# Values of two heads as half-width products, and scores by quarters of the array, in a two-layer perceiver kernel

## The chip, the cores and the metric

The kernel runs on one core of one Trainium2 chip. The number that counts is the device time of one execution in microseconds (us). Five engines work side by side on a core: TensorE (PE, with PEld for its weight loads), VectorE (DVE), ScalarE (ACT), GpSimd (POOL) and SyncE (SP), which here issues the DMAs. They are tied together by semaphores alone: an engine runs its own list of instructions in order, and a `wait_ge` stops it until the semaphore has the value.

TensorE multiplies a stationary operand (`lhsT`, at most 128 partitions by 128 columns, loaded by LDWEIGHTS) by a moving one (at most 512 columns, streamed by MATMUL). The partitions are what is summed over, and the stationary columns become the partitions of the result in PSUM. PSUM is used here as eight banks of 512 f32 columns.

## The reference, cut to what matters

Sixteen batches of 64 latent rows of width 256 (`x`) pass two layers. Each has a cross attention to a context of 1024 rows, a self attention and a feed-forward part. Three places matter here.

```
# layer 0, cross attention (16 heads of 64), scores over 1024 context rows
v = einsum('bsd,dhe->bshe', ctx, Wv) + bv
out = einsum('bqhd,hde->bqe', softmax(q k / 8) v, Wo) + bo

# layer 1, cross attention (8 heads of 64), 1024 context rows and 64 latent rows
out = (softmax(q k / 8) v) @ Wo

# layer 1, self attention (16 heads of 64) within the 64 rows of a batch
raw = einsum('bshe,bthe->bsth', Q, K / 8)
A = gelu(softmax(raw) V);  x = x + X + A @ Wpost      # X: the normalized rows
```

The kernel multiplies the softmax weights by the context rows first and by `Wv` afterwards, which gives the same sums: (weights x context) x Wv. The first factor is a head's average of the context, 256 numbers for each of 64 query rows.

## The kernel before, in words

A tile t (0 to 7) is 128 rows: two batches of 64. Heads go in pairs, since two heads of 64 fill 128 partitions.

**Layer 0's cross attention** takes 64 steps q = 8t + n. A step is one batch and four heads (two pairs). For each pair the function `scores` makes 128 x 1024 scores in f32r with three passes over high and low parts, VectorE finds each row's maximum (`peak`, L952 to L959), ScalarE takes the exponential, VectorE divides, TensorE transposes the weights (L1793), ScalarE and VectorE copy them out as high and low parts (`probT1`), and `average` (L1810) multiplies them by the context into bank U. VectorE copies U to `u1` (L979).

Then `values(q)` multiplies `u1` by `Wv1` (L1820). For a pair its operands are 128 stationary columns of `Wv1` (two heads of 64) and 128 moving columns (the averages of the same two heads, 64 rows each), and each is summed over two halves of the 256 context features. So each head's weights meet both heads' averages, and of the 128 x 128 result only the two 64 x 64 blocks on the diagonal are wanted. VectorE's `values` (L989) takes those out with one operation for a head, adds the bias and writes `attn1`. Once in eight steps `outputs(t)` (L1827) multiplies `attn1` by `Wo1`, right behind `values`; VectorE adds the result to `x`.

**Layer 1's cross attention** has 64 steps as well (batch and pair of heads), and half as many calls of `average4` (L2095) and `values4` (L2104), one for two steps, with the same form and the same diagonal blocks, copied by VectorE's `values4` (L1391) to `attn4`; `outputs4` (L2111) comes once in eight steps.

**Layer 1's self attention** of tile t - 1 runs inside the steps of tile t. `scores5` (L2144) is its part here. For one pair of heads and one batch the stationary operand is 128 columns of `qz5`, where the queries of that batch stand beside zeros (so that rows of the other batch get nothing), and the moving operand is `k_bd5`, where the keys of the two heads stand as a block diagonal with zeros. The two batches are summed into the same 128 x 128 block. VectorE's `peak5` (L1443, L1445) subtracts the row maxima and writes `sm5`.

The order of work is written out by hand: four long functions, one an engine, each with a loop over t and n in which the calls stand in the order in which they are to run. On TensorE each of the calls mentioned waits by semaphore for its inputs and gives a count when it is done.

Of the kernel before, what the change touches and what calls it, by code (L numbers as in the profile page):

```python
# [14 lines left out]
P = 128  # L15
# [859 lines left out]
def vector_program(dve, k):  # L875
# [508 lines left out]
    def values4(s):  # L1384
# [4 lines left out]
        for h in range(2):  # L1389
            r = slice(h * S, (h + 1) * S)  # L1390
            dve.tensor_copy(k.attn4[r, first:first + 2, b * S:(b + 1) * S],  # L1391
                            U[r, 0:2 * P].rearrange("p (r n) -> p r n", r=2)[:, :, r]).then_inc(k.v4_at, 1)
# [47 lines left out]
    def peak5(t, at=2):  # L1440
# [4 lines left out]
        dve.tensor_tensor(k.sm5[:, :, :, :].rearrange("p m h k -> p (m h) k"), ps,  # L1445
                          k.top5[:, :].unsqueeze(2).broadcast_to([P, 2 * M5, S]), ALU.subtract).then_inc(k.v5_sub, 1)
# [271 lines left out]
def tensor_program(pe, k):  # L1718
# [79 lines left out]
    def average(q):  # L1798
        b = q // 4 % 2
        pe.wait_ge(k.v1_PTlow, 2 * (2 * q + 2))  # L1800
        if q:
            pe.wait_ge(k.v1_at, 2 * q)
# [11 lines left out]
    def values(q):  # L1814
        s = q % 4
        pe.wait_ge(k.v1_u, q + 1)
        for pr in range(2):
            pair = 2 * s + pr
            for kk in range(KD):
                m = pe.matmul(U[:, pr * P:(pr + 1) * P], k.Wv1[:, kk, pair * P:(pair + 1) * P],  # L1820
                              k.u1[:, kk, pr * P:(pr + 1) * P], start=kk == 0, stop=kk == KD - 1)
        m.then_inc(k.p1_OB, 1)

    def outputs(t):
        pe.wait_ge(k.v1_at, 2 * (8 * t + 8))
# [252 lines left out]
    def average4(s, kk):  # L2078
        t, b = s // 4, s // 2
        if kk == 0:  # L2080
            pe.wait_ge(k.v4_PT, 2 * (2 * s + 2))
            pe.wait_ge(k.a4_PT, 2 * s + 2)
            if s:
                pe.wait_ge(k.v4_at, 2 * s)
# [13 lines left out]
    def values4(s):  # L2098
        first = 2 * (s % 2)
        pe.wait_ge(k.a4_u, 2 * s + 2)  # L2100
        for pr in range(2):
            pair = first + pr
            for kk in range(KD):
                m = pe.matmul(U[:, pr * P:(pr + 1) * P], k.w_v4[:, kk, pair * P:(pair + 1) * P],  # L2104
                              k.u4[:, kk, pr * P:(pr + 1) * P], start=kk == 0, stop=kk == KD - 1)
        m.then_inc(k.p4_V, 1)

    def outputs4(t):
        pe.wait_ge(k.v4_at, 2 * (4 * t + 4))
# [30 lines left out]
    def scores5(t, ps=TP):  # L2140
        pe.wait_ge(k.a5_qkv, 3 * t + 2)
        for pair in range(M5):
# [353 lines left out]
```

## Time and profile before

| | us |
|---|---|
| median of 3 runs | 2305.87 (2305.36 to 2307.93) |
| the profiled execution | 2304.99 |
| its span in the trace | 2303.7 |
| TensorE busy | 2217.6 |
| VectorE busy | 1531.8 |
| ScalarE busy | 822.4 |
| GpSimd busy | 611.7 |

The span is the time from the first instruction to the last. Busy time is the sum of the stretches in which an engine has something in work. TensorE's products overlap: the next one starts while the results of the one before still come out. A product's own duration is therefore longer than its share of the time, and what it costs is the distance from its start to the next start. A f32 product leaves two records in the trace, an f32r product or a transpose one.

The three long stretches of the run are the layer 0 stage (up to some 1160 us), the layer 1 stage (up to some 2150 us), and the routed feed-forward part at the end.

### The profile page before, as it was taken

The page shows a single profiled execution, that of the slowest core. Times are in us where ns is not written, and L with a number is a line of the kernel's source. Part 1 is how long each engine was busy: PE and PEld are TensorE (multiplying, and loading weights), DVE is VectorE, ACT ScalarE, POOL GpSimd, SP SyncE. Part 2 cuts the span into 40 slices and gives each one's busy share as a digit, 9 for nine tenths or more (in the row PEclk, how much of TensorE's full clock was granted, in tenths as well). Part 3 has the DMA queues.
Part 4 walks back from the last instruction along what each step waited for, and adds up shares of the span by engine and source line. Part 5 has one row for each costly group of instructions (what it writes and reads, how often), then busy time and mean ns, then how long its engine had stood idle before and what let it go on. Part 6 is the DMA issues. An engine that isn't in the chain of part 4 may idle for free.

```text
span 2303.7 us, 34313 instructions
## 1 busy us (share of the span) xinstructions
PE 2217.6 (96%) x13424; PEld 1885.4 (82%) x13424; DVE 1531.8 (66%) x3114; ACT 822.4 (36%) x1448; POOL 611.7 (27%) x508
## 2 busy tenths in 40 slices
PE   6999999999999999999979999999999999999999
PEld 5988988889888998889857777777777777777778
DVE  6877767676676776767766766575766666666432
ACT  2334333353433434334432433333333333333320
POOL 5333123341233422232132322222222222220000
PEclk8999999999999999999989999999999999999999
DMA  6110101101011010111222122212121212121233
GB/s 220 38 37 19 37 19 38 38 19 38 19 38 37 19 38 19 38 38 38 85 92 74 55 66 65 72 56 92 56 92 55 81 58 66 54 74 37 91 123 127
DMA packets 95776, 135.65 MB, mean 59 GB/s; under 512 B 7360, under 2 KB 81024, under 8 KB 95616
## 3 DMA queue, kind: packets, MB, share of 16 engines
q1 hardware_dynamic: 95040, 132.91, 18.3%
q8 instruction: 108, 1.77, 0.3%
q10 hardware_dynamic: 576, 0.54, 0.1%
q14 instruction: 52, 0.43, 0.1%
HBM read 132.26 MB, written 1.18 MB: 58 GB/s over the span
## 4 chain that ended last, share of the span: by engine, by line
PE 84%; DVE 12%; ACT 2%; issue 2%; DMA 0%; ACTq 0%; DVEq 0%
PE bank L1810 14%; PE bank L1783 14%; PE bank L2095 10%; PE bank L2063 9%; PE bank L2048 6%; PE bank L1793 4%; PE bank L2121 3%; PE bank L2074 2%; PE bank L1756 2%; PE bank L1820 2%; DVE ctx_buf L1176 1%; PE bank L1745 1%; PE bank L1827 1%; PE bank L2144 1%; PE bank L2394 1%
## 5 line engine op out<-in xcount | busy, mean ns | idle before, releaser
L585 ACT ACTIVATE probT_high<-bank 128x512 fp32r<-128x512 f32 x256 | 139.2, 596 | 461.6 <-PE bank L1793 461.6
L1810 PE MATMUL bank<-probT_high,ctx_high 128*128 128x256 f32 x1024 | 295.8, 289 | 1.6 <-DVE probT_low L972 1.6
L1810 PE MATMUL bank<-probT_high,ctx_low 128*128 128x256 f32 x1024 | 288.2, 281 | 0.0
L1810 PE MATMUL bank<-probT_low,ctx_high 128*128 128x256 f32 x1024 | 288.1, 281 | 0.0
L443 POOL TENSOR_TENSOR ctx_high<-ctx_raw,ones 128x512 fp32r<-128x512 f32 x64 | 72.8, 1138 | 714.5 <-DVE stats_c L890 714.5
L2095 PE MATMUL bank<-probT,ctx_buf 128*128 128x256 f32 x1024 | 236.3, 384 | 4.5 <-issue 2.9
L2063 PE MATMUL bank<-kcs,q_bd 128*128 128x512 f32 x512 | 232.4, 597 | 1.4 <-DVE kcs L1353 1.4
L510 POOL TENSOR_TENSOR ctxT_low<-xn,ctxT_high 128x512 fp32r<-128x512 f32 x64 | 86.6, 1385 | 521.2 <-ACT ctxT_high L686 521.2
L2095 PEld LDWEIGHTS bank<-probT,ctx_buf 128*128 128x128 f32 x1024 | 193.7, 192 | 38.0 <-issue 6.4
L1783 PE MATMUL bank<-ctxT_high,qp_high 128*128 128x512 f32 x512 | 213.6, 417 | 5.2 <-DVE qp_low L918 5.2
L952 DVE TENSOR_REDUCE mx<-bank 128x1 f32<-128x1024 f32 x128 | 156.3, 1221 | 76.7 <-PE bank L1783 76.3
L1353 DVE SCALAR_TENSOR_TENSOR kcs<-bank,kbias,rope 128x512 f32<-128x512 f32 x256 | 179.5, 743 | 36.3 <-PE bank L2048 35.5
L1783 PE MATMUL bank<-ctxT_high,qp_low 128*128 128x512 f32 x512 | 201.8, 394 | 0.0
L1783 PE MATMUL bank<-ctxT_low,qp_high 128*128 128x512 f32 x512 | 201.1, 393 | 0.0
L1810 PEld LDWEIGHTS bank<-probT_high,ctx_high 128*128 128x128 f32 x1024 | 193.0, 188 | 3.7 <-DVE probT_low L972 2.0
L1810 PEld LDWEIGHTS bank<-probT_low,ctx_high 128*128 128x128 f32 x1024 | 193.0, 188 | 1.7 <-issue 1.7
L1810 PEld LDWEIGHTS bank<-probT_high,ctx_low 128*128 128x128 f32 x1024 | 192.7, 188 | 0.0
L709 ACT ACTIVATE prob<-bank,few 128x1024 f32<-128x1024 f32 x64 | 71.5, 1116 | 332.8 <-DVE few L1363 332.8
L972 DVE TENSOR_TENSOR probT_low<-bank,probT_high 128x512 fp32r<-128x512 f32 x256 | 164.6, 685 | 33.6 <-ACT probT_high L585 32.3
L2063 PEld LDWEIGHTS bank<-kcs,q_bd 128*128 128x128 f32 x512 | 93.2, 192 | 94.8 <-issue 94.6
L577 ACT ACTIVATE prob<-bank,nb 128x1024 f32<-128x1024 f32 x128 | 143.2, 1118 | 68.3 <-DVE nb L959 67.9
L1793 PE MATMUL bank<-ident,prob 128*128 128x128 f32 x1024 | 134.3, 274 | 5.8 <-DVE qp_low L918 3.5
(326 smaller groups left out, 4560.5 us busy)
## 6 DMA issues: line engine op xcount, KB each, us to landing
ctxT_raw<-in_ctx_T SPq DMA_DIRECT2D x16, 1024.0 KB, 5.0
ctx_raw<-in_ctx SPq DMA_DIRECT2D x16, 1024.0 KB, 5.7
xn<-in_ctx_T SPq DMA_DIRECT2D x16, 1024.0 KB, 4.9
big<-stats_rows SPq DMA_DIRECT2D x64, 256.0 KB, 5.9
ctx_buf<-in_ctx SPq DMA_DIRECT2D x16, 1024.0 KB, 5.4
big<-in_L_attn_Wq SPq DMA_DIRECT2D x8, 1024.0 KB, 4.9
big<-in_L_ffn_W SPq DMA_DIRECT2D x8, 1024.0 KB, 7.5
big<-in_L_attn_Wpost SPq DMA_DIRECT2D x7, 1024.0 KB, 5.4
```

The costliest lines, as they stand in the source:

```text
L510: pool.tensor_tensor(k.ctxT_hl4[1][:, kk, cols], k.stage4[:, kk, cols], k.ctxT_hl4[0][:, kk, cols], ALU.subtract).then_inc(k.g_cT, 1)
L577: act.activation(k.prob1[pr][:, :], k.banks[pr][:, :], ACT.Exp, bias=k.nb1[pr][:, 0:1], scale=SCALE1, accum_out=k.rs1[pr][:, 0:1]).then_in ...
L585: act.activation(k.probT1[0][:, hf * 4:(hf + 1) * 4, pr * P:(pr + 1) * P], TP[hf].rearrange("p (c q) -> p c q", c=4), ACT.Copy).then_inc(k ...
L952: dve.tensor_reduce(k.mx1[pr][:, :], k.banks[pr][:, :], AX.X, ALU.max).then_inc(own.sem, 1)
L972: dve.tensor_tensor(k.probT1[1][at], TP[hf].rearrange("p (c q) -> p c q", c=4), k.probT1[0][at], ALU.subtract).then_inc(k.v1_PTlow, 1)
L1353: m = dve.scalar_tensor_tensor(k.kcs4[:, part, cols], KPS[:, cols], k.kbias4[:, m_:m_ + 1], k.rope4[:, part, cols], ALU.add, ALU.mult)
L1783: m = pe.matmul(k.banks[pr][:, cols], k.qp1[q % 2][a][:, kk, pr * P:(pr + 1) * P], k.ctxT_hl[b][c][:, kk, cols], start=kk == 0 and a + c == 0,
L1793: m = pe.transpose(TP[c // 4][:, (c % 4) * P:(c % 4 + 1) * P], k.prob1[pr][:, c * P:(c + 1) * P], ident[:, :])
L1810: m = pe.matmul(U[:, kk * 2 * P:(kk + 1) * 2 * P], k.ctx_hl[b][a][:, c, kk * P:(kk + 1) * P], k.probT1[p][:, c, :], start=c == 0 and a + p ...
L2048: m = pe.matmul(KPS[:, cols], k.w_k4_hl[w][:, kk, m_ * P:(m_ + 1) * P], k.ctxT_hl4[c][:, kk, cols], start=kk == 0 and w + c == 0, stop=kk ...
L2063: pe.matmul(SPS[:, cols], k.q_bd4[:, part, m_, b % 2, :], k.kcs4[:, part, cols], start=part == 0, stop=part == 1)
L2095: m = pe.matmul(U[:, kk * 2 * P:(kk + 1) * 2 * P], src, k.probT4[s % 2][:, c, :], start=c == 0, stop=c == KC)
```

## The change: one product for each head

In `values` and `values4` each head gets products of its own. The stationary operand is that head's 64 columns of the weights, the moving one its 64 columns of averages, and the result goes to the partitions 0 to 63 for the first head of a pair and 64 to 127 for the second, in the same 64 columns of the bank. The unwanted blocks are no longer computed, and the two wanted ones lie one above the other, so one VectorE operation on 128 partitions takes both out. The semaphores `v1_at` and `v4_at` count half as far.

In `scores5` a product now has 64 partitions, 64 stationary columns and 64 moving ones: the head chooses the rows of the array (its half of the partitions of `qz5` and `k_bd5`) and the bank, the batch chooses the columns of the array and with them the partitions of the result. The zeros of both operands are left out, and nothing is summed over two products. Since a head now has a bank of its own, the scores lie in the order (head, pair), and the subtraction in `peak5` reads them in that order.

```diff
-        for h in range(2):
-            r = slice(h * S, (h + 1) * S)
-            bias = k.bv1[r, 2 * s:2 * s + 2].unsqueeze(2).broadcast_to([S, 2, S])
-            dve.tensor_tensor(k.attn1[r, 2 * s:2 * s + 2, b * S:(b + 1) * S],
-                              U[r, 0:2 * P].rearrange("p (r n) -> p r n", r=2)[:, :, r], bias,
-                              ALU.add).then_inc(k.v1_at, 1)
+        bias = k.bv1[:, 2 * s:2 * s + 2].unsqueeze(2).broadcast_to([P, 2, S])
+        dve.tensor_tensor(k.attn1[:, 2 * s:2 * s + 2, b * S:(b + 1) * S],
+                          U[:, 0:2 * S].rearrange("p (r n) -> p r n", r=2), bias, ALU.add).then_inc(k.v1_at, 1)
...
-            dve.tensor_copy(k.attn4[r, first:first + 2, b * S:(b + 1) * S],
-                            U[r, 0:2 * P].rearrange("p (r n) -> p r n", r=2)[:, :, r]).then_inc(k.v4_at, 1)
+        dve.tensor_copy(k.attn4[:, first:first + 2, b * S:(b + 1) * S],
+                        U[:, 0:2 * S].rearrange("p (r n) -> p r n", r=2)).then_inc(k.v4_at, 1)
...
-        dve.tensor_tensor(k.sm5[:, :, :, :].rearrange("p m h k -> p (m h) k"), ps,
-                          k.top5[:, :].unsqueeze(2).broadcast_to([P, 2 * M5, S]), ALU.subtract).then_inc(k.v5_sub, 1)
+        top = k.top5[:, :].rearrange("p (h m) -> p h m", h=2).unsqueeze(3).broadcast_to([P, 2, M5, S])
+        dve.tensor_tensor(k.sm5[:, :, :, :].rearrange("p m h k -> p h m k"), ps.rearrange("p (h m) k -> p h m k", h=2), top,
+                          ALU.subtract).then_inc(k.v5_sub, 1)
...
         for pr in range(2):
-            pair = 2 * s + pr
             for kk in range(KD):
-                m = pe.matmul(U[:, pr * P:(pr + 1) * P], k.Wv1[:, kk, pair * P:(pair + 1) * P],
-                              k.u1[:, kk, pr * P:(pr + 1) * P], start=kk == 0, stop=kk == KD - 1)
+                for h in range(2):
+                    at = (2 * s + pr) * P + h * S
+                    m = pe.matmul(U[h * S:(h + 1) * S, pr * S:(pr + 1) * S], k.Wv1[:, kk, at:at + S],
+                                  k.u1[:, kk, pr * P + h * S:pr * P + (h + 1) * S], start=kk == 0, stop=kk == KD - 1)
         m.then_inc(k.p1_OB, 1)
...
         for pair in range(M5):
-            for b in range(BT):
-                m = pe.matmul(ps[pair // 4][:, pair % 4 * P:(pair % 4 + 1) * P], k.qz5[:, pair, b * S:b * S + P],
-                              k.k_bd5[:, pair, b, :, :], start=b == 0, stop=b == BT - 1)
+            for h in range(2):
+                r = slice(h * S, (h + 1) * S)
+                for b in range(BT):
+                    m = pe.matmul(ps[h][b * S:(b + 1) * S, pair * S:(pair + 1) * S], k.qz5[r, pair, 2 * b * S:(2 * b + 1) * S],
+                                  k.k_bd5[r, pair, b, h, :], start=True, stop=True)
         m.then_inc(k.p5_S, 1)
```

`values4` on TensorE changes as `values` does, with `w_v4` and `u4`.

The calls keep their places; what changes is what a call issues. This is TensorE's list at a step of layer 0 before: the end of the scores of the next step (L1783), the values (L1820), the transposes (L1793). A row has the line, the operation, result and operands, stationary columns x moving columns, and how many.

```order
L1783 MATMUL bank<-ctxT_high,qp_1_high 128x512
L1783 MATMUL bank<-ctxT_low,qp_1_high 128x512
L1783 MATMUL bank<-ctxT_high,qp_1_low 128x512
L1820 MATMUL bank<-u,big 128x128 x4
L1793 MATMUL bank<-ident,prob_1 128x128 x8
```

And the same place after, where the lines have moved up by two to four (L1783 is L1779, L1820 is L1818, L1793 is L1789):

```order
L1779 MATMUL bank<-ctxT_high,qp_1_high 128x512
L1779 MATMUL bank<-ctxT_low,qp_1_high 128x512
L1779 MATMUL bank<-ctxT_high,qp_1_low 128x512
L1818 MATMUL bank<-u,big 64x64 x8
L1789 MATMUL bank<-ident,prob_1 128x128 x8
```

Four wide products have become eight narrow ones, between the same neighbours. On TensorE in layer 1, the scores of the self attention stand between the scores of the cross attention (L2063, L2067) and its next keys (L2048). Before:

```order
L2063 MATMUL bank<-kcs,q_bd 128x512 x4
L2067 MATMUL bank<-kl,q_bd 128x64
L2144 MATMUL bank<-k_bd,qz 128x128 x16
L2048 MATMUL bank<-ctxT_high,w_k_high 128x512
L2048 MATMUL bank<-ctxT_low,w_k_high 128x512
```

And after:

```order
L2061 MATMUL bank<-kcs,q_bd 128x512 x4
L2065 MATMUL bank<-kl,q_bd 128x64
L2146 MATMUL bank<-k_bd,qz 64x64 x32
L2046 MATMUL bank<-ctxT_high,w_k_high 128x512
L2046 MATMUL bank<-ctxT_low,w_k_high 128x512
```

Sixteen products of 128 x 128 have become 32 of 64 x 64 at the same place.

## Rows read from the trace of the kernel before

**Rows 1.** The page: busy time by engine, and the chain that ended last.
```profile
PE 2217.6 (96%) x13424; PEld 1885.4 (82%) x13424; DVE 1531.8 (66%) x3114; ACT 822.4 (36%) x1448; POOL 611.7 (27%) x508
...
PE 84%; DVE 12%; ACT 2%; issue 2%; DMA 0%; ACTq 0%; DVEq 0%
```
**Rows 2.** Windows of two stages: stretch, length, busy time by engine, PEclk, DMA.
```profile
60.00:1150.00 1090.00, 1068.19 (x7423) 978.08 (x7422) 778.39 (x1589) 442.49 (x715) 321.55 (x268) 1.00 0.11 34
1250.00:2140.00 890.00, 876.57 (x4461) 677.12 (x4460) 588.07 (x1160) 301.36 (x593) 215.66 (x163) 1.00 0.21 64
```
**Rows 3.** TensorE's waits: line, what it waited for, us in all, times, longest.
```profile
PE bank L1827 <- DVE attn L989: 9.8, 7, 1.4
...
PE bank L2111 <- DVE attn L1391: 4.9, 7, 0.7
```
**Rows 4.** Timeline of TensorE, a values visit of layer 0: start, us, instructions.
```profile
510.46 0.39 PE L1783 MATMUL bank<-ctxT_high,qp_low 128*128 128x512 f32 x1
510.69 1.05 PE L1820 MATMUL bank<-u,big 128*128 128x128 f32 x8
511.58 0.82 PE L1793 MATMUL bank<-ident,prob 128*128 128x128 f32 x6
```
**Rows 5.** Groups by line and form, TensorE: busy us, mean ns of one.
```profile
L1820 PE MATMUL bank<-u,big 128*128 128x128 f32 x512 | 67.6, 275 | 1.3 <-DVE u L979 1.3
...
L2161 PE MATMUL bank<-smT,vbd 128*128 128x64 f32 x256 | 29.6, 274 | 0.5 <-issue 0.5
...
L1768 PE MATMUL bank<-wqbk,xT 128*64 128x16 f32 x64 | 5.1, 212 | 0.0
```
**Rows 6.** Timeline of TensorE, one block of the self attention's scores.
```profile
1368.24 3.79 PE L2144 MATMUL bank<-k_bd,qz 128*128 128x128 f32 x32
1371.79 0.47 PE L2048 MATMUL bank<-ctxT_high,w_k_high 128*128 128x512 f32 x1
```
**Rows 7.** Timeline of TensorE, a values visit of layer 1 and what follows.
```profile
1411.24 0.33 PE L2067 MATMUL bank<-kl,q_bd 128*128 128x64 f32 x2
1411.41 1.11 PE L2104 MATMUL bank<-u,w_v 128*128 128x128 f32 x8
1412.36 3.68 PE L2161 MATMUL bank<-smT,vbd 128*128 128x64 f32 x32
```
**Rows 8.** Timeline of TensorE around the block L1768.
```profile
950.22 0.28 PE L1810 MATMUL bank<-probT_low,ctx_high 128*128 128x256 f32 x1
950.34 0.28 PE L1810 MATMUL bank<-probT_high,ctx_low 128*128 128x256 f32 x1
950.55 0.64 PE L1768 MATMUL bank<-wqbk,xT 128*64 128x16 f32 x8
951.12 1.09 PE L1793 MATMUL bank<-ident,prob 128*128 128x128 f32 x8
951.97 0.47 PE L1783 MATMUL bank<-ctxT_high,qp_high 128*128 128x512 f32 x1
```
**Rows 9.** Timeline of VectorE and TensorE ahead of an output product of layer 0.
```profile
168.58 1.23 DVE L952 TENSOR_REDUCE mx<-bank 128x1 f32<-128x1024 f32 x1 [1.27 <-PE bank L1783]
...
170.16 0.60 DVE L989 TENSOR_TENSOR attn<-bank,bv 64x128 f32<-64x128 f32 x2
...
170.82 0.92 PE L1827 MATMUL bank<-big,attn 128*128 128x256 f32 x3 [1.39 <-DVE attn L989]
```
**Rows 10.** Groups by line and form, VectorE.
```profile
L989 DVE TENSOR_TENSOR attn<-bank,bv 64x128 f32<-64x128 f32 x128 | 36.8, 287 | 3.3 <-PE bank L1820 1.2
L883 DVE COPY xT<-bank 128x256 f32<-128x256 f32 x48 | 19.8, 417 | 18.2 <-PE bank L1724 13.5 <-PE bank L2304 4.6
L1437 DVE COPY vbd<-bank 64x256 f32<-64x256 f32 x32 | 13.3, 417 | 8.4 <-PE bank L2136 8.1
```
**Rows 11.** Two windows at the start of layer 1, one behind the other.
```profile
1238.00:1241.40 3.40, 2.18 (x18) 2.19 (x19) 3.33 (x8) 1.12 (x5) 0.00 (x0) 1.00 0.00 0
1241.40:1244.80 3.40, 3.40 (x10) 2.69 (x9) 1.45 (x7) 0.00 (x0) 0.00 (x0) 0.50 0.00 0
```

More of the change, by code:

```diff
@@ L1388, in values4 @@
             dve.wait_ge(k.p4_out, t)
-        for h in range(2):
-            r = slice(h * S, (h + 1) * S)
-            dve.tensor_copy(k.attn4[r, first:first + 2, b * S:(b + 1) * S],
-                            U[r, 0:2 * P].rearrange("p (r n) -> p r n", r=2)[:, :, r]).then_inc(k.v4_at, 1)
+        dve.tensor_copy(k.attn4[:, first:first + 2, b * S:(b + 1) * S],
+                        U[:, 0:2 * S].rearrange("p (r n) -> p r n", r=2)).then_inc(k.v4_at, 1)
     def outputs4(t):
@@ L1801, in average @@
         if q:
-            pe.wait_ge(k.v1_at, 2 * q)
+            pe.wait_ge(k.v1_at, q)
         if q % 8 == 0 and q:
@@ L1817, in values @@
         for pr in range(2):
-            pair = 2 * s + pr
             for kk in range(KD):
-                m = pe.matmul(U[:, pr * P:(pr + 1) * P], k.Wv1[:, kk, pair * P:(pair + 1) * P],
-                              k.u1[:, kk, pr * P:(pr + 1) * P], start=kk == 0, stop=kk == KD - 1)
+                for h in range(2):
+                    at = (2 * s + pr) * P + h * S
+                    m = pe.matmul(U[h * S:(h + 1) * S, pr * S:(pr + 1) * S], k.Wv1[:, kk, at:at + S],
+                                  k.u1[:, kk, pr * P + h * S:pr * P + (h + 1) * S], start=kk == 0, stop=kk == KD - 1)
         m.then_inc(k.p1_OB, 1)
     def outputs(t):
-        pe.wait_ge(k.v1_at, 2 * (8 * t + 8))
+        pe.wait_ge(k.v1_at, 8 * t + 8)
         for mm in range(M1):
@@ L2083, in average4 @@
             if s:
-                pe.wait_ge(k.v4_at, 2 * s)
+                pe.wait_ge(k.v4_at, s)
             if s % 4 == 0:
@@ L2101, in values4 @@
         for pr in range(2):
-            pair = first + pr
             for kk in range(KD):
-                m = pe.matmul(U[:, pr * P:(pr + 1) * P], k.w_v4[:, kk, pair * P:(pair + 1) * P],
-                              k.u4[:, kk, pr * P:(pr + 1) * P], start=kk == 0, stop=kk == KD - 1)
+                for h in range(2):
+                    at = (first + pr) * P + h * S
+                    m = pe.matmul(U[h * S:(h + 1) * S, pr * S:(pr + 1) * S], k.w_v4[:, kk, at:at + S],
+                                  k.u4[:, kk, pr * P + h * S:pr * P + (h + 1) * S], start=kk == 0, stop=kk == KD - 1)
         m.then_inc(k.p4_V, 1)
     def outputs4(t):
-        pe.wait_ge(k.v4_at, 2 * (4 * t + 4))
+        pe.wait_ge(k.v4_at, 4 * t + 4)
         for m_ in range(M4):
@@ L2142, in scores5 @@
         for pair in range(M5):
-            for b in range(BT):
-                m = pe.matmul(ps[pair // 4][:, pair % 4 * P:(pair % 4 + 1) * P], k.qz5[:, pair, b * S:b * S + P],
-                              k.k_bd5[:, pair, b, :, :], start=b == 0, stop=b == BT - 1)
+            for h in range(2):
+                r = slice(h * S, (h + 1) * S)
+                for b in range(BT):
+                    m = pe.matmul(ps[h][b * S:(b + 1) * S, pair * S:(pair + 1) * S], k.qz5[r, pair, 2 * b * S:(2 * b + 1) * S],
+                                  k.k_bd5[r, pair, b, h, :], start=True, stop=True)
         m.then_inc(k.p5_S, 1)
```

## The prediction, made before the changed kernel ran

> **What bounds the kernel now.** I read the busy shares and the chain of waits first [rows 1]: TensorE is busy 96% of the 2303.7 us span and 84% of the chain that ends last is its own work. The windows of the two long stages say the same more sharply [rows 2]: 1068.2 of 1090 us in the cross attention of layer 0 and 876.6 of 890 us in layer 1, both at a granted clock of 1.00 (2.4 GHz). What TensorE waits for there is small, and part of it stands beside this change [rows 3]: seven waits of 9.8 us in all for `attn1` (L989) and seven of 4.9 us for `attn4` (L1391). So a nanosecond on TensorE is a nanosecond of the kernel nearly everywhere, and one on VectorE only at those output products. Then I looked for the pace of single products, since the change turns each wide one into two narrow ones.
>
> **How a pace is read.** A timeline row joins n products of a line; its length, less the length of its last product, over n - 1 is the distance from start to start. In [rows 4] L1820 takes 1.05 us for 8 records of 0.275 us each (form row in [rows 5]): (1.05 - 0.275)/7 = 0.111 us. Each written f32 product leaves two records (L1820: 64 visits x 4 products, 512 records). The scores at L2144: (3.79 - 0.275)/31 = 0.113 us [rows 6]. L2161, whose moving side is only 64 wide, has the same pace, (3.68 - 0.274)/31 = 0.110 us [rows 7]; so at 128 stationary columns halving the moving side alone buys nothing, and what sets the pace there is the weight load.
>
> **Values, what goes and what comes.** A visit now is 4 products, 8 records. After, it is 8 products with 64 stationary columns and 64 moving ones, 16 records, half of them to the upper and half to the lower partitions of the bank. The multiply work halves, the number of records doubles. No row shows 64 by 64. The nearest is the product of the queries with the bias, L1768: 64 stationary columns, 16 moving, 8 records in a row [rows 8]: (0.64 - 0.21)/7 = 0.061 us, call it 0.06. A moving side of 64 streams in about 0.055 us (the pair L2067 in [rows 7]: 0.33 long, last record up to 0.275), no more than that, so I take 0.06 per record: 16 records cost 0.96 us, where the 8 old ones cost 8 x 0.111 = 0.89. Already the narrow form doesn't win.
>
> To this comes what [rows 8] show at both edges of the L1768 block. Ahead of it, the last L1810 starts at 950.34 and the first L1768 at 950.55, 0.21 apart, where L1810 products stand 0.12 apart: +0.09. Behind it, the last L1768 starts at 950.55 + 0.43 = 950.98 and L1793 at 951.12: 0.14 instead of 0.06, +0.08; and L1793's own eight take (1.09 - 0.27)/7 = 0.117 apart where 0.109 is its pace in the visit of [rows 4] ((0.82 - 0.27)/5 = 0.110), +0.05 in all. Between full-width lines no such gap stands: L1783 to L1820 is 0.23, the pace of L1783 itself [rows 4]. I read it as a price for going to the half-width array and back, about 0.22 us a visit. If only the way there or only the way back cost something behind a 512-wide product, about 0.1 us of it would go, and if neither did, all 0.22. From above: a wait for the whole length of the 0.39 us record ahead of it [rows 4] would put the first narrow product 0.16 behind its usual place in layer 0 instead of 0.09, 64 x 0.07 = +4.5 us.
>
> One visit of layer 0, from the first L1820 to the start of L1793: now 511.58 - 510.69 = 0.89 us. After: 0.09 + 15 x 0.06 + 0.14 + 0.05 = 1.18. So +0.29 us, 56 times (the 8 visits that are followed by the output product apart): **+16.2 us**.
> One visit of layer 1 [rows 7]: the last of L2067's pair starts at 1411.30, L2104 at 1411.41, the next line at 1412.36: 1.06 us. After: 0.06 of stream, 0.09, 0.90, 0.14, 0.05 = 1.24. So +0.18, 24 times: **+4.3 us**.
>
> **The output visits.** In layer 0 VectorE is late, not TensorE [rows 9]: it reduces the maxima from 168.58, reaches `attn1` at 170.16, and L1827 starts at 170.82. The longer values end under that. One of the two VectorE operations goes. An operation on 64 partitions lasts as long as one on 128 (L1437 and L883 both 417 ns at 256 elements), so one of 287 ns stays and one goes [rows 10]: 8 x -0.29 = **-2.3 us**. In layer 1 TensorE waits for the copy directly: 8 x (+0.11 for the longer product block, its way back hidden in the wait) and 8 x -0.29: **-1.4 us**. The other 80 operations saved on VectorE (23 us) are no bound: they and TensorE's own delay can only eat into its small remaining waits (22 us idle of 1090 and 13 of 890 [rows 2], the output products' 15 among them); I take **-1.5 us** for both.
>
> **Scores of layer 1's self attention.** Now 32 records, 3.55 us from the first L2144 to L2048 [rows 6], 8 times. After: 64 records on quarters of the array. At the same 0.06: 63 x 0.06 + 0.14 + 0.05 + 0.04 (the way there, behind a 64-wide product as in layer 1's visit) = 4.01. **+0.46 x 8 = +3.7 us.** The bound above is a product that loads and streams in turn, 0.06 + 0.055 = 0.115 per record; the bound below is 0.03, the smallest distance of two starts in these rows (L1793's last at 951.94, L1783 at 951.97). The subtraction that reads the new order of heads (L1445) moves the same 1024 elements in the same runs of 64, 0; its price if wrong would be 8 short waits beside other TensorE work, as VectorE waits there.
>
> **Sum.** 16.2 + 4.3 - 2.3 - 1.4 - 1.5 + 3.7 = +19.0 us on the profiled execution of 2304.99 us (span 2303.7 and 1.3 around it), that is 2324. The median of the runs shown is 0.9 higher; I predict 2325.
>
> **Rival 1, the quarters and halves run side by side (faster).** If loading and streaming in one part of the array overlap those in another, records follow at 0.03. A layer 0 visit is then 0.09 + 15 x 0.03 + 0.19 = 0.73, -0.16 x 56 = -9.0; layer 1 0.79, -0.27 x 24 = -6.5; output visits -2.3 and 8 x (-0.34 - 0.29) = -5.0; scores 63 x 0.03 + 0.23 = 2.12, -1.43 x 8 = -11.4. Sum -34: 2272. It decides at a pace below 0.04, where a values visit breaks even. For it: all L1768 records go to one half, so the trace never tries two. Against it: every full-width f32 line here moves at its load, and the loads of two halves read the same partitions. The Trainium skill speaks for it in TensorE: Matmul & The Clock Gate, Part 3 (Measured speedup vs the span model): three column tiles ran 2.38 times and four row tiles 3.07 times as fast as one by one, with 512 moving columns. No row of this trace has such a form.
> **Rival 2, only the scores overlap (still slower).** Their two halves of rows load from different partitions. Between 0.03 and 0.06 per record: 63 x 0.045 + 0.23 = 3.07, -0.48 x 8 = -3.9 instead of +3.7: 2317.
> **Rival 3, load and stream in turn (much slower).** 0.115 per record when the halves alternate: visits 0.09 + 15 x 0.115 + 0.19 = 2.0, +1.1 x 88 = +98, scores +3.9 x 8 = +31: about 2430. Against it: L1768 already loads 64 columns at each 0.06 while the one before is in work. The Trainium skill has a rule that would make it so for the values: TensorE: Matmul & The Clock Gate, Part 3 (The mechanism), lets a load pass under running products only where the row group differs. The trace contradicts it as far as it goes, by the 0.061 of L1768 and the 0.111 of L1820, both of one row group.
> **Rival 4, the clock.** A block of 3.8 us on a quarter of the array may let the granted clock fall to 0.50 (1.2 GHz). That has been seen after a window with 2.18 of 3.40 us busy, for 3.4 us [rows 11]; 3.4 us at half speed lose 1.7, x 8 = +14: 2339. Against: the averages L2161 move only 64 columns and the clock of their whole stage is 1.00 [rows 2, 7].
>
> **How the numbers follow.** Forecast 0.56, rival 1 0.19, rival 2 0.12, rival 4 0.08, rival 3 0.05. A measurement of this kernel tells about 0.2% (4.6 us) from no change. Rival 1 is half the time only partly there, and then may land within 0.2%: faster 0.17, same 0.07, slower 0.76. The range leaves out rival 3 and the deeper half of rival 1: 2290 to 2341. The forecast alone is good for 2313 to 2334: 0.055 to 0.065 per record is 96 x 15 x 0.005 = 7 us each way, and the edges' bound above is 4.5.
>
> **What would show it.** In the changed profile: L1818 and its twin in layer 1 with 64*64 forms, 1024 and 512 records, about 0.06 apart, and 0.3 us from the last L1783 start to the first of them; TensorE's busy time up by some 20 us; waits of the output products shorter by 0.3 us each; scores blocks of 4 us. Starts 0.03 apart prove rival 1, 0.115 rival 3, a granted clock of 0.5 behind the scores rival 4. The forecast is wrong if the edges cost nothing next to a 512-wide product (then the sum is about 0 instead of +19), or if alternating halves changes the pace in either direction.

## The result and the profile after

The changed kernel takes 2265.43 us (median of 4 runs, 2263.7 to 2268.74), the kernel before 2305.61 (4 runs on the same chip): the ratio is 0.983, 95% interval 0.9813 to 0.9846. It is 40 us faster. The forecast was 2325, 19 us slower, with the range 2290 to 2341. The sign is wrong. The time lies below the range, and also below the 2272 of rival 1, whose mechanism is the one that the runs show.

The page of the changed kernel, busy time and chain, against [rows 1]:

```profile
PE 2180.2 (96%) x14448; PEld 1824.0 (81%) x14448; DVE 1497.2 (66%) x3018; ACT 823.4 (36%) x1448; POOL 612.2 (27%) x508
...
PE 86%; DVE 10%; ACT 2%; issue 2%; ACTq 0%; DVEq 0%
```

TensorE has 1024 records more and 37 us less of busy time. It still bounds the kernel. VectorE is busy 35 us less; the chain leans on it for 10% instead of 12%.

Two of the changed groups, TensorE by line and form (busy us, mean ns of one), against [rows 5]. L1818 was L1820, L2146 was L2144 (and L2103, further below, was L2104):

```profile
L1818 PE MATMUL bank<-u,big 128*64 128x64 f32 x1024 | 43.9, 228 | 1.2 <-DVE u L979 1.2
...
L2146 PE MATMUL bank<-k_bd,qz 64*64 64x64 f32 x512 | 9.3, 221 | 0.0
```

Twice as many records, and 43.9 us where L1820 had 67.6. The second group's 512 records cost 9.3 us, 0.018 each. The timelines show how. TensorE at a values visit of layer 0 that has nothing to wait for, and at one block of the scores, to be read as [rows 4] and [rows 6]:

```profile
469.74 0.39 PE L1779 MATMUL bank<-ctxT_high,qp_low 128*128 128x512 f32 x1
470.05 0.69 PE L1818 MATMUL bank<-u,big 128*64 128x64 f32 x16
470.67 0.71 PE L1836 MATMUL bank<-xT,w_qkv 128*128 128x128 f32 x4
...
1355.23 0.33 PE L2065 MATMUL bank<-kl,q_bd 128*128 128x64 f32 x2
1355.50 1.16 PE L2146 MATMUL bank<-k_bd,qz 64*64 64x64 f32 x64
1356.59 0.50 PE L2046 MATMUL bank<-ctxT_high,w_k_high 128*128 128x512 f32 x1
```

By the reading of the prediction, length less the last record over n - 1: L1818 (0.69 - 0.22)/15 = 0.031 us from start to start, and L2146 (1.16 - 0.22)/63 = 0.015. Two halves of the array bring the starts to half the distance that one part has, four quarters to a fourth. The two edges of the block stand as forecast: 0.31 from the last L1779 to the first L1818, where full-width products stand 0.23 apart, and 470.67 - 470.05 - 15 x 0.031 = 0.15 from the last one to the next line.

The weight loads do the same. PEld in another visit of layer 0:

```profile
487.85 0.55 PEld L1818 LDWEIGHTS bank<-u,big 128*64 128x64 f32 x16 [0.35 <-issue]
```

Sixteen loads begin and end within 0.55 us, each of them 0.138 us long. With all sixteen in one half (experiment 3) they take 1.01 us. So the loads of the two halves pass side by side, although both read the same 128 partitions.

### The profile page after: what moved, and what is told of

It is laid out like the page before. It is cut to its first block, busy times and chain, and to the rows that moved or that the text cites. A ratio compares the mean times of both kernels' runs of the same rounds, so it can differ in the third digit from the quotient of the medians.

```text
span 2262.4 us, 36265 instructions
## 1 busy us (share of the span) xinstructions
PE 2180.2 (96%) x14448; PEld 1824.0 (81%) x14448; DVE 1497.2 (66%) x3018; ACT 823.4 (36%) x1448; POOL 612.2 (27%) x508
## 4 chain that ended last, share of the span: by engine, by line
PE 86%; DVE 10%; ACT 2%; issue 2%; ACTq 0%; DVEq 0%
PE bank L1779 15%; PE bank L1806 14%; PE bank L2093 10%; PE bank L2061 9%; PE bank L2046 5%; PE bank L1789 5%; PE bank L1752 3%; PE bank L2120 3%; PE bank L2072 2%; PE bank L1818 1%; PE bank L1825 1%; PE bank L2396 1%; PE bank L2414 1%; PE bank L1864 1%; PE bank L2163 1%
## 5 line engine op out<-in xcount | busy, mean ns | idle before, releaser
L2093 PE MATMUL bank<-probT,ctx_buf 128*128 128x256 f32 x1024 | 234.5, 382 | 3.6 <-issue 2.9
L2093 PEld LDWEIGHTS bank<-probT,ctx_buf 128*128 128x128 f32 x1024 | 192.7, 191 | 36.9 <-issue 6.4
L1779 PE MATMUL bank<-ctxT_high,qp_high 128*128 128x512 f32 x512 | 213.5, 417 | 5.2 <-DVE qp_low L918 5.2
L1779 PE MATMUL bank<-ctxT_high,qp_low 128*128 128x512 f32 x512 | 202.0, 394 | 0.0
L1779 PE MATMUL bank<-ctxT_low,qp_high 128*128 128x512 f32 x512 | 201.0, 393 | 0.0
L1789 PE MATMUL bank<-ident,prob 128*128 128x128 f32 x1024 | 135.7, 276 | 8.5 <-DVE qp_low L918 4.4
```

The lines of the kernel that those rows point to most:

```text
L1779: m = pe.matmul(k.banks[pr][:, cols], k.qp1[q % 2][a][:, kk, pr * P:(pr + 1) * P], k.ctxT_hl[b][c][:, kk, cols], start=kk == 0 and a + c == 0,
L1789: m = pe.transpose(TP[c // 4][:, (c % 4) * P:(c % 4 + 1) * P], k.prob1[pr][:, c * P:(c + 1) * P], ident[:, :])
L2093: m = pe.matmul(U[:, kk * 2 * P:(kk + 1) * 2 * P], src, k.probT4[s % 2][:, c, :], start=c == 0, stop=c == KC)
```

## The experiments

Theory A: each half or quarter of the array loads and streams on its own, at the pace that one such part has alone (0.058 us a record here, which is the 0.061 of L1768 and the 0.062 of experiment 3 without the longer first gap of a block), and what is in several parts runs at the same time. Theory B: the gain came from VectorE's relief. Theory C: it came from the scores alone. Theory D: a narrow product is simply quick, wherever it goes. Each run is compared with the kernel before on the same chip (its medians there: 2306.01, 2305.91 and 2305.05 us).

**1. Values alone.** The scores' part of the change undone.

```diff
-            for h in range(2):
-                r = slice(h * S, (h + 1) * S)
-                for b in range(BT):
-                    m = pe.matmul(ps[h][b * S:(b + 1) * S, pair * S:(pair + 1) * S], k.qz5[r, pair, 2 * b * S:(2 * b + 1) * S],
-                                  k.k_bd5[r, pair, b, h, :], start=True, stop=True)
+            for b in range(BT):
+                m = pe.matmul(ps[pair // 4][:, pair % 4 * P:(pair % 4 + 1) * P], k.qz5[:, pair, b * S:b * S + P],
+                              k.k_bd5[:, pair, b, :, :], start=b == 0, stop=b == BT - 1)
```

> The changed kernel with the scores of layer 1's self attention (and the subtraction behind them) as before; the half-width values stay. Theory A (two halves of the array load and stream at the same time, each at 0.058 us a record, so two records each 0.058): a visit of layer 0 takes 0.09 + 7 x 0.058 + 0.15 + 0.05 = about 0.72 instead of 0.89, layer 1 0.2 less, output visits 0.3 and 0.56 less: -9.5 - 5 - 2.3 - 4.5 = -20, 2285. Theory B (the gain is VectorE's: half as many operations) gives the same here, but its gain sits at the output products and in waits, not in shorter values blocks. Theory C (all of the gain is in the scores): 2305.

Measured: 2284.47 us, ratio 0.9911 (0.9896 to 0.9926): -21.5.

**2. Scores alone.** The other half of the change, put into the kernel before.

> The kernel before with only the scores of layer 1's self attention by quarters (and the subtraction that goes with it). Theory A (four quarters at once): a block of 64 records is 16 rounds of 0.058, so 1.0 us and 0.3 for the edges instead of 3.55: -2.3 x 8 = -18, 2288. If only the two row halves work at once: 64 x 0.029 + 0.3 = 2.15, -11, 2294. Theory B (VectorE): 0, since no VectorE operation goes, 2306. Theory C: -40, 2266.

Measured: 2287.93 us, ratio 0.9919 (0.9904 to 0.9934): -18.1. The two parts make -39.6 of the -40.2 of the whole. Theory C falls with both. Theory B can't hold for this half, which has no VectorE operation less.

**3. The narrow products all in one half.** Scores as before the change, products head by head, and two VectorE operations a visit again. The kernel leaves out the second head's bias and adds the first head's in its place, so its values are not those of the reference; the work is the same in kind and amount.

```diff
-                    m = pe.matmul(U[h * S:(h + 1) * S, pr * S:(pr + 1) * S], k.Wv1[:, kk, at:at + S],
+                    m = pe.matmul(U[0:S, h * P + pr * S:h * P + (pr + 1) * S], k.Wv1[:, kk, at:at + S],
```

> The first experiment with one thing changed: both heads' half-width products go to the lower half of the array and of the bank, one after the other, so nothing can run side by side; VectorE takes them out with two operations again. The second head's bias is replaced by the first's. Scores as before. Theory A: the pace is that of one half alone, 0.058, which is the world that the prediction described: values +0.29 x 56 + 0.18 x 24 + 0.11 x 8 = +21, 2327. Theory D (a half-width product is by itself as fast as 0.03, wherever it goes): values blocks as short as in the first experiment, 2290, with only the two VectorE operations' 4 to 5 us given back.

Measured: 2327.72 us, ratio 1.0094 (1.0077 to 1.0111): +21.7. TensorE in this kernel, a values visit of layer 0 and its weight loads, and then its line group:

```profile
459.89 1.15 PE L1821 MATMUL bank<-u,big 128*64 128x64 f32 x16
...
459.89 1.01 PEld L1821 LDWEIGHTS bank<-u,big 128*64 128x64 f32 x16 [0.35 <-issue]
```

```profile
L1821 PE MATMUL bank<-u,big 128*64 128x64 f32 x1024 | 73.3, 225 | 1.2 <-DVE u L979 1.2
```

(1.15 - 0.22)/15 = 0.062 from start to start, the longer first gap of a block included. The form, the number of records and the stationary and moving sizes are those of L1818 above, which costs 43.9 us where this costs 73.3. This is the pace that the prediction took, and its sum for the values, +21.4, comes within a microsecond of the time. That is partly luck. By the rows a visit of layer 0 costs 0.09 + 1.08 and 0.05 or 0.10 behind it instead of 0.89, which is +0.33 or +0.38 where +0.29 was taken; a visit of layer 1 costs +0.33 where +0.18 was taken. Together that is some +27. A slower TensorE also waits less: for the normalized rows (`xs`) 3.5 us where the kernel before has 5.9, for the self attention's gelu 0.4 and not 1.6, for `probT_low` in the transposes 0.5 and not 2.3, together -5.4, which leaves some 22. Theory D falls: narrow products alone make the kernel slower. What makes them pay is that two are in work at once: against experiment 1 the visits are longer by 1.08 - 0.62 = 0.46 us, 88 x 0.46 = 40 of the 43 us between the two kernels.

**4. Head by head.** The loops over the head and over the two halves of the context features turned, so that the halves of the array alternate every four records and not every two.

```diff
-            for kk in range(KD):
-                for h in range(2):
+            for h in range(2):
+                for kk in range(KD):
```

> The changed kernel with the order of the values products turned: for a pair, both products of the first head, then both of the second (before: alternating). The halves of the array alternate every four records instead of every two. Theory A1 (TensorE looks far enough ahead to start the other half over four records): no change against the changed kernel, 2265. Theory A2 (only direct neighbours can run at once): only every second pair of neighbours overlaps, a visit takes 12 rounds instead of 8, +0.23 x 88 = +20, 2285. Both could lie between.

Measured: 2271.95 us, ratio 0.9854 (0.9839 to 0.9868): 4 to 6.5 above the changed kernel, by the ratios and by the medians, nearer to theory A1 than to A2. The block in the same place, TensorE:

```profile
470.88 0.73 PE L1818 MATMUL bank<-u,big 128*64 128x64 f32 x16
471.54 0.71 PE L1836 MATMUL bank<-xT,w_qkv 128*128 128x128 f32 x4
```

0.73 us instead of 0.69, and 0.66 to the next line instead of 0.62: 0.04 x 88 = 3.5 us. If only direct neighbours could run at once, each visit would be 0.23 longer. So TensorE starts the second head's records although four records of the first stand ahead of them in its list. What may be left beyond 3.5 us is within the intervals of the two kernels.

**5. Scores by rows alone.** Row halves kept; the stationary side 128 columns wide again.

```diff
-                    m = pe.matmul(ps[h][b * S:(b + 1) * S, pair * S:(pair + 1) * S], k.qz5[r, pair, 2 * b * S:(2 * b + 1) * S],
-                                  k.k_bd5[r, pair, b, h, :], start=True, stop=True)
+                    m = pe.matmul(ps[h][:, pair * S:(pair + 1) * S], k.qz5[r, pair, b * S:b * S + P],
+                                  k.k_bd5[r, pair, b, h, :], start=b == 0, stop=b == BT - 1)
```

> The changed kernel with the scores of layer 1's self attention split by rows alone: a head has its half of the rows and its bank, but the stationary side is 128 columns wide again (a batch beside zeros) and the two batches are summed. 64 records. Theory A (each part of the array works alone, at a pace set by its own load: 128 columns 0.112 us, and the two row halves at once): 64 x 0.056 = 3.6 us for a block instead of 1.1 in the changed kernel, +2.5 x 8 = +20, 2285; nothing is won over the 3.55 of full width. If loads of two row halves can't pass side by side: 64 x 0.112 = 7.2, +6 x 8 = +49, 2314.

Measured: 2288.08 us, ratio 0.9923 (0.9903 to 0.9944).

**6. Scores by columns alone.** All 128 rows, the batch in its half of the columns, 128 moving columns.

```diff
+            for b in range(BT):
+                m = pe.matmul(ps[pair // 4][b * S:(b + 1) * S, pair % 4 * P:(pair % 4 + 1) * P],
+                              k.qz5[:, pair, 2 * b * S:(2 * b + 1) * S], k.k_bd5[:, pair, b, :, :], start=True, stop=True)
```

> The changed kernel with those scores split by columns alone: a batch has its half of the columns (64 stationary columns, all 128 rows with the zeros of the head's block diagonal), the moving side is 128 wide again. 32 records. Theory A: a record lasts 0.11 us (its stream), two at once: 32 x 0.055 = 1.8 us for a block, +0.7 x 8 = +5.5, 2271. If only the loads and not the streams of two column halves pass side by side: 32 x 0.11 = 3.5, +2.4 x 8 = +19, 2284.

Measured: 2270.7 us, ratio 0.9848 (0.9826 to 0.987). TensorE, one block of the scores each, by rows (first fence) and by columns (second):

```profile
1360.94 3.84 PE L2146 MATMUL bank<-k_bd,qz 64*128 64x64 f32 x64
1364.71 0.50 PE L2046 MATMUL bank<-ctxT_high,w_k_high 128*128 128x512 f32 x1
```

```profile
1356.15 1.97 PE L2143 MATMUL bank<-k_bd,qz 128*64 128x128 f32 x32
1358.05 0.50 PE L2045 MATMUL bank<-ctxT_high,w_k_high 128*128 128x512 f32 x1
```

By rows: 3.77 us for the block (3.6 expected), (3.84 - 0.27)/63 = 0.057 a record, half of the 0.111 of a load of 128 columns: two at once, but twice as many as before, so nothing won over the 3.55 of full width. By columns: 1.90 us (1.8 expected), (1.97 - 0.28)/31 = 0.055, half of a stream of 128. With both: 1.09. So the loads of two row halves pass side by side, and the loads and streams of two column halves; the 0.015 of the quarters, whose streams last about 0.055 us [rows 7], is reached only if the streams of the row halves do it too. A part's pace here is the larger of its own load and its own stream.

**7. Two operations on VectorE again.**

```diff
-        dve.tensor_copy(k.attn4[:, first:first + 2, b * S:(b + 1) * S],
-                        U[:, 0:2 * S].rearrange("p (r n) -> p r n", r=2)).then_inc(k.v4_at, 1)
+        for h in range(2):
+            r = slice(h * S, (h + 1) * S)
+            m = dve.tensor_copy(k.attn4[r, first:first + 2, b * S:(b + 1) * S],
+                                U[r, 0:2 * S].rearrange("p (r n) -> p r n", r=2))
+        m.then_inc(k.v4_at, 1)
```

(and the same in layer 0)

> The changed kernel with VectorE taking the values out by two operations on 64 partitions again, as before the change. What the single operation is worth. By the trace: 0.29 us at each of the 16 output products, +4.6, 2270, and nothing at the other 80. Theory B (VectorE's relief carried much of the gain): +15 or more, 2280.

Measured: 2277.52 us, ratio 0.9875 (0.9851 to 0.9898): 12 above the changed kernel by the medians, 9 to 10 by the ratios. TensorE's waits in this kernel (line, what for, us in all, times, longest), then those of the changed kernel, then one of the kernel before:

```profile
PE bank L1831 <- DVE attn L989: 11.6, 7, 1.7
...
PE bank L1726 <- DVE xs L880: 6.3, 7, 1.5
...
PE bank L2116 <- DVE attn L1391: 4.9, 7, 0.7
...
PE bank L2099 <- ACT sm L774: 2.8, 4, 1.3
```

```profile
PE bank L1825 <- DVE attn L987: 9.5, 7, 1.4
...
PE bank L1720 <- DVE xs L880: 3.8, 7, 1.5
...
PE bank L2110 <- DVE attn L1386: 2.8, 7, 0.4
...
PE bank L2093 <- ACT sm L774: 0.4, 1, 0.4
```

```profile
PE bank L1724 <- DVE xs L880: 5.9, 7, 1.5
```

The output products' waits are 4.2 us apart (4.6 expected). The other 80 operations are not free: the wait for the normalized rows (`xs`) is 2.5 us apart and the one for the gelu of the self attention's averages (`sm`, L774) 2.4. At both places VectorE, or ScalarE behind it, is what comes last. The first of them is not new: it takes 5.9 us in the kernel before, and [rows 3] show only the waits of the output products. So VectorE's half of the change is worth some 10 us of the 40 once the values are short. Theory B has that much truth in it, against 6.1 in the prediction (2.3 at the output products of each layer, 1.5 for all the rest).

**8. One more trip into the narrow form.** In 31 visits the second pair's products stand behind the transposes.

```diff
             if q:
-                values(q - 1)
+                values(q - 1, (0,) if split else (0, 1))
...
             transposed(q, 1)
+            if split:
+                values(q - 1, (1,))
```

> The changed kernel with one more way into the half-width array and back in 31 visits of layer 0 (the steps 2, 3, 4 and 7 of eight): the values of the first pair of heads stay in their place, those of the second come behind the transposes that follow. Same products, another order. Theory A with a price for each change of width, 0.09 there, 0.04 + 0.05 back: +0.18 x 31 = +5.6, plus the two half-filled first and last rounds, 31 x 0.05 = +1.5: 2272. If the price is only that of a wait that had been there anyway: 0, 2265.

Measured: 2281.27 us, ratio 0.9892 (0.9867 to 0.9916), 13 to 16 above the changed kernel. More than expected. TensorE in a split visit, and then one of its waits:

```profile
440.34 0.45 PE L1818 MATMUL bank<-u,big 128*64 128x64 f32 x8
440.73 1.09 PE L1789 MATMUL bank<-ident,prob 128*128 128x128 f32 x8
441.75 0.45 PE L1818 MATMUL bank<-u,big 128*64 128x64 f32 x8
442.13 0.50 PE L1779 MATMUL bank<-ctxT_high,qp_high 128*128 128x512 f32 x1
```

```profile
PE bank L1789 <- DVE probT_low L972: 7.7, 9, 1.5
```

The two halves of the visit take 0.39 and 0.38 to the start of the next line, the unsplit one 0.62 (above): 0.15 more; the transposes between them take 1.02, where those behind an unsplit visit take 0.85 (507.66 to 508.51 in the changed kernel): another 0.17. So a trip costs 0.32 us here and not 0.23, 31 x 0.32 = 9.9 us, and TensorE's wait for `probT_low`, 7.7 us here, is longer than the 4.1 of the changed kernel, probably because the values now reach VectorE a microsecond later. That makes 13.5 of the 13 to 16. The price of a trip is real, and 0.1 larger than the 0.22 of the prediction.

**9 to 12. Where else the form pays.** The changed kernel again, and three kernels that build on one another: the averages of layer 1's self attention, the scores of layer 0's, and its averages.

> The changed kernel once more, on the same chip as the three that follow, which build on it: 2265 and a ratio of 0.983 to the kernel before, as measured first.

Measured: 2267.72 us, ratio 0.9836 (0.9819 to 0.9852).

```diff
+        for n in range(M5):
+            for b in range(BT):
+                for h in range(2):
+                    pair, r = (n + 4 * h) % M5, slice(h * S, (h + 1) * S)
+                    at = pair % 4 * P + b * S
+                    m = pe.matmul(ps[pair // 4][r, at:at + S], k.vbd5[r, pair, b, h, :],
+                                  k.smT5[r, pair, b * S:(b + 1) * S], start=True, stop=True)
```

> The changed kernel with the averages of layer 1's self attention (weights times values, a block diagonal of two heads) by two quarters of the array as well: a head has its half of the rows and its half of the columns, 64 stationary and 64 moving columns, and the two heads that follow each other write different banks. Theory A: 64 records, two at once, 32 x 0.058 = 1.9 us and 0.25 for the edges instead of 3.49 for the block: -1.4 x 8 = -11, 2254. If only quarters that read the same rows, or that write the same bank, run side by side: 64 x 0.058 = 3.7 + 0.25, +0.5 x 8 = +4, 2269.

Measured: 2263.89 us, ratio 0.9822 (0.9808 to 0.9837): -3.8, not -11. TensorE's block is as short as expected. Its timeline, then the same place in the changed kernel, and then one of this kernel's waits:

```profile
1399.83 2.08 PE L2165 MATMUL bank<-smT,vbd 64*64 64x64 f32 x64
1401.84 0.50 PE L2046 MATMUL bank<-ctxT_high,w_k_high 128*128 128x512 f32 x1
```

```profile
1397.02 3.79 PE L2163 MATMUL bank<-smT,vbd 128*128 128x64 f32 x32
1400.62 0.48 PE L2046 MATMUL bank<-ctxT_high,w_k_high 128*128 128x512 f32 x1
```

```profile
PE bank L2093 <- ACT sm L774: 7.7, 6, 2.1
```

2.01 us instead of 3.60 in the changed kernel, where the block carries 0.1 more than the 3.49 of [rows 7] because it stands behind the narrow values. But a wait of 7.7 us takes more than half of it back (0.4 in the changed kernel, experiment 7's second fence): L2093 waits for the averages' gelu. ScalarE begins the gelu 5.4 us behind the start of the visit's values (1399.21), in the changed kernel 6.1 us (1402.47 behind 1396.41): 0.7 earlier, where the block is 1.6 shorter. ScalarE of this kernel at that place:

```profile
1401.78 1.12 ACT L709 ACTIVATE prob<-bank,few 128x1024 f32<-128x1024 f32 x1 [5.47 <-DVE few L1360]
...
1403.30 1.28 ACT L774 ACT_TABLE_LOAD   x1
...
1404.59 1.08 ACT L774 ACTIVATE sm<-bank 128x512 f32<-128x512 f32 x2
```

The exponential of the next step stands ahead of the gelu on ScalarE, then a table load of 1.28 us; the gelu ends at 1405.67, L2093 starts at 1405.73, and the products that had covered all this are gone. Here the narrow form was worth 12.7 us of TensorE's time (8 x 1.59) and the kernel got 3.8, under a third of it.

```diff
         for c in range(2):
             mask_scores(TP[c], k.mask[:, :], 8)
+        for c in range(2):
             for b in range(BT):
-                m = pe.matmul(TP[c], k.qz2[:, c, b * S:b * S + P], k.km2[t][:, c, b, :, :], start=False,
-                              stop=b == BT - 1)
+                m = pe.matmul(TP[c][b * S:(b + 1) * S, :], k.qz2[:, c, 2 * b * S:(2 * b + 1) * S],
+                              k.km2[t][:, c, b, :, :], start=False, stop=True)
```

> The one before and also the scores of layer 0's self attention by halves of the columns: a batch has 64 stationary columns instead of 128 with zeros, moving side 512 wide as before, both masks written ahead of them. Four products of two records with 0.429 us of stream each, now two at once: 1.72 and 0.25 instead of 3.43 us: -1.45 x 8 = -12 against the one before, 2242. If long streams don't pass side by side: 8 x 0.429 as before, +0.25 x 8 = +2.

Measured: 2250.65 us, ratio 0.9762 (0.9748 to 0.9777): -13 against the one before. Long streams pass side by side too. The line group of this kernel, then that of the changed one:

```profile
L1865 PE MATMUL bank<-xn,qz 128*64 128x512 f32 x56 | 13.6, 605 | 0.0
```

```profile
L1864 PE MATMUL bank<-xn,qz 128*128 128x512 f32 x56 | 26.3, 592 | 0.0
```

Half the time for the same products. Two batches that had been summed over zeros now go to two halves of the columns.

```diff
-            m = pe.matmul(TP[j // 4][:, (j % 4) * width:(j % 4 + 1) * width], k.smT2[:, j, :],
-                          k.vbd2[:, j, :, :, :], start=True, stop=True)
+            part = TP[j // 4][:, (j % 4) * width:(j % 4 + 1) * width].rearrange("p (h b e) -> p h b e", h=2, b=BT)
+            for b in range(BT):
+                m = pe.matmul(part[b * S:(b + 1) * S, :, b, :], k.smT2[:, j, b * S:(b + 1) * S],
+                              k.vbd2[:, j, :, b, :], start=True, stop=True)
```

> The one before and also the averages of layer 0's self attention by halves of the columns (a batch's 64 stationary columns, 34 moving): 32 records, two at once, 16 x 0.058 = 0.93 and 0.25 instead of 1.8 us: -0.6 x 8 = -5, 2238. If VectorE or ScalarE are late by then in the steps concerned: up to 0.

Measured: 2245.22 us, ratio 0.974 (0.9725 to 0.9754), -5.4 against the one before. This version beats both kernels: 60 us under the kernel before, 20 to 22 under the changed one.

## Why the prediction was wrong

**What bounds the kernel**: held. TensorE is busy 96% before and after, 37 us less in all, and the kernel is 40 us shorter.

**The pace of a narrow record, the step that failed.** The prediction took 0.06 us for every record, from L1768, and let it stand for two halves and for four quarters. That number is right for one part of the array (0.062 in experiment 3, whose +21.7 us stand against 16.2 + 4.3 + 0.9 = +21.4 of the prediction's own terms, with the luck told there). What failed was to let the records of different parts follow one another: they run at once, at 0.031 for two parts and 0.015 for four. With the measured rows in place of the 0.06, the prediction's terms read:

| term | predicted | by the rows after |
|---|---|---|
| visits of layer 0 | +16.2 | 35 x (0.62 + 0.09 + 0.05 - 0.89) + 21 x (0.62 + 0.09 + 0.10 - 0.89) = -6.2 |
| visits of layer 1 | +4.3 | 9 x (0.82 + 0.03 - 0.98) + 15 x (0.82 + 0.10 - 1.06) = -3.3 |
| output visits, layer 0 | -2.3 | 8 x -0.31 = -2.5 |
| output visits, layer 1 | -1.4 | 8 x (1.34 - 1.98) = -5.1 |
| scores | +3.7 | 8 x (1.09 + 0.12 - 3.55) = -18.7 |
| other VectorE relief | -1.5 | some -5 (experiment 7) |
| sum | +19.0 | -41 |

against -40.2 measured. The last term is no row. Between the kernel before and the changed one, the wait for `xs` fell from 5.9 to 3.8 us and the one for the gelu from 1.6 to 0.4, while the one for `probT_low` in the transposes rose from 2.3 to 4.1: together -1.5, which would make the sum -37. The interval of the ratio, -35.5 to -43.1 us, holds both, so the last 4 us stay open.

Two of the prediction's edges show in this table. In 21 visits of layer 0 and 15 of layer 1 the line behind the values is one of f32 products (L1838, L1894 and L1905; L2121 and L2161), and it becomes 0.10 us longer, not 0.05. And in nine of the 24 visits of layer 1 the keys stand behind the values, where the distance before was 0.98 and not the 1.06 of [rows 7]. The line behind a visit of layer 0 and the transposes after it, in the kernel before; the same transposes in the changed kernel (the lines ahead of them are shown with the result); then a visit of layer 1 with the keys behind it, in the kernel before:

```profile
474.51 0.61 PE L1838 MATMUL bank<-xT,w_qkv 128*128 128x128 f32 x4
474.96 1.04 PE L1793 MATMUL bank<-ident,prob 128*128 128x128 f32 x8
...
471.22 1.04 PE L1789 MATMUL bank<-ident,prob 128*128 128x128 f32 x8
...
1262.71 1.11 PE L2104 MATMUL bank<-u,w_v 128*128 128x128 f32 x8
1263.58 0.48 PE L2048 MATMUL bank<-ctxT_high,w_k_high 128*128 128x512 f32 x1
```

The four products of L1838 take 474.96 - 474.51 = 0.45 us, those of L1836 471.22 - 470.67 = 0.55. In layer 1 it is 1263.58 - 1262.71 = 0.87, and 0.11 from the line ahead.

The lines behind the two layer 1 terms, of the changed kernel, TensorE, a plain visit and one with the output product, to be read as [rows 7] (the values L2103 stand between the lines shown):

```profile
1336.12 0.33 PE L2065 MATMUL bank<-kl,q_bd 128*128 128x64 f32 x2
...
1337.00 3.84 PE L2120 MATMUL bank<-xT,big 128*128 128x128 f32 x32
...
1306.85 0.33 PE L2065 MATMUL bank<-kl,q_bd 128*128 128x64 f32 x2
...
1308.19 1.99 PE L2110 MATMUL bank<-w_o,attn 128*128 128x256 f32 x8 [0.39 <-DVE attn L1386]
```

The 1.98 and, for layer 0's output visits, the start of the values, from the timeline of the kernel before:

```profile
168.38 1.05 PE L1820 MATMUL bank<-u,big 128*128 128x128 f32 x8
...
1318.88 0.33 PE L2067 MATMUL bank<-kl,q_bd 128*128 128x64 f32 x2
...
1320.86 1.35 PE L2111 MATMUL bank<-w_o,attn 128*128 128x256 f32 x5 [0.70 <-DVE attn L1391]
```

1320.86 - 1318.88 = 1.98, and from 168.38 to L1827 at 170.82 [rows 9] 2.44. The changed kernel has 2.04 there, and 0.09 more for the way to it:

```profile
450.30 0.69 PE L1818 MATMUL bank<-u,big 128*64 128x64 f32 x16
452.34 3.72 PE L1825 MATMUL bank<-big,attn 128*128 128x256 f32 x16 [1.36 <-DVE attn L987]
```

**The edges**: right at the block itself: 0.09 on the way there, behind a 512-wide product too, and 0.15 on the way back. The 0.05 in the line behind was right for transposes and half of what f32 products show. What the edges cost in a visit (0.22 taken) showed as 0.32 for a whole extra trip.

**The output visits**: the mechanism held; in layer 1 the shorter block came on top of it.

**The 80 other operations of VectorE**: mis-sized. "No bound" was true of a TensorE that gets slower: in experiment 3, with all 96 second operations in place, the wait for `xs` fell from 5.9 to 3.5 us. For a faster one, the waits that VectorE and ScalarE release stand or grow (6.3 for `xs` in experiment 7), and the saved operations buy them back: some 5 us where 1.5 was taken.

**Rival 1** had the mechanism, and its 0.03 for the values was right (0.031 measured). Its floor of 0.03 for every form was wrong for the quarters, 0.015: 7 us. Against that, its visits of both layers came out 6 us less good than its -9.0 - 6.5, so that it ends as near as 2272 is partly luck. Its chance was 0.19, and neither reason against it was a measurement of two halves: every full-width f32 line moved at its load, and the loads of two halves read the same partitions. Experiments 1 and 6 show that such loads pass side by side all the same. **Rival 2** named the scores alone as able to overlap, by rows; the columns do it as well. **Rival 3** fell, and so does the rule that it leaned on, in the Trainium skill's TensorE: Matmul & The Clock Gate, Part 3 (The mechanism), that a load passes under running products only where the row group differs (the paragraph ahead of that rule also allows a load into the background weight buffer): in L1818 the row group is the same throughout, and 16 loads of 0.138 us take 0.55. That same part's measured speedups spoke for rival 1 and were right in kind: 2.38 for three column tiles there, here starts 0.031 instead of 0.062 us apart for two. **Rival 4**: the granted clock stays 1.00 (2.4 GHz) in both stages, as these windows of the changed kernel show:

```profile
60.00:1130.00 1070.00, 1051.29 (x7855) 942.22 (x7855) 749.42 (x1514) 439.05 (x710) 321.93 (x268) 1.00 0.11 34
1230.00:2100.00 870.00, 860.47 (x4949) 656.71 (x4950) 580.94 (x1145) 302.25 (x593) 215.40 (x163) 1.00 0.22 66
```

## What to carry to other kernels

Where a product has at most 64 useful stationary columns or 64 useful rows (heads of 64, block diagonals, batches beside zeros), price it as rounds: the records per part of the array, each at the larger of that part's load and stream, with all parts at work at once, and add about 0.3 us for going there and back. Four wide f32 products in a row, the fewest tried here, gained 0.08 to 0.14 us a visit; the form gains most where both sides are narrow. A row with a single part in use says nothing about two at once, so the range has to leave room for both. Then look for what the shorter block had been covering: experiment 10 got under a third of its TensorE time, because a gelu and its table load had stood under the block.

## What the runs showed of the hardware

Loads of two column halves that read the same 128 partitions pass side by side, as do those of two row halves: 0.031, 0.057 and 0.055 us a record in experiments 1, 5 and 6, where a part alone has 0.058 (64 columns loaded) and the full width 0.111 (128 loaded). The 0.055 stands for streams of 128 columns, 0.11 in each half. Four quarters reach 0.015 a record, so handing out the instructions was no limit down to that (experiment 2). TensorE starts records of the other half although four of the first stand ahead of them in its list (experiment 4: 0.04 us a visit, not 0.23). Two products with 512 moving columns in two column halves take the time of one (experiment 11: 13.6 us for what took 26.3). Going from full width to a half and back costs 0.09 us ahead of the block and 0.15 from its last start to the next line where no wait covers it, and the next line is 0.05 (transposes) or 0.10 us (f32 products with 128 stationary columns) longer.
